# A fused two-layer attention kernel: start, attention tail and last loop ordered by hand, a late query division, and copies and normalisations moved between engines

## The diff under test

- Loads: the rows of the input come in three parts (0 to 3, 4 to 7, 8 to 15), the modulation weights in two; the q and k norm weights come as one row and are spread by a matmul with ones; the projection weights and the last eight input sequences are issued by SyncE. The sine's table load is issued ahead of the first square.
- Head: POOL makes the input's reciprocal roots by a power instead of VectorE's Newton steps, and seeds `vpad`; VectorE and POOL each make half of the rotary table; ScalarE squares and sums sequences 8 to 15 row by row (`accum_out`).
- Ramp: steps -8 to -1 are replaced by a list written by hand on each engine. Sequences 0 to 5 take turns with two banks (`front_bank`); the early scores use two more (`score_bank`); `qk` has four buffers. VectorE normalises sequence 0, ScalarE masks keys and queries of sequence 1. The second Newton step per head is of higher order (10 operations instead of 12).
- The bias products move from the ramp into steps 10 to 13; the bias split on POOL moves behind the second pair of the feed-forward stage; style, biases and centred weights on VectorE into steps 8, 13 and 14.
- Attention tail: `b_step` is split in `b_first`, `b_input`, `b_rest`, which are laid among the attention's parts; from step 10 on the first weighted values stand ahead of `queries_and_max`.
- Last loop: `qe` is turned undivided and VectorE multiplies `y` by `qrec` out of PSUM (late division), which drops `qx` on POOL and the `y` copy on ScalarE; ScalarE makes `xs4` from `y` with scale and bias, with -mean * rstd from POOL (`nmr3`), for pairs below `DRAIN` = 6, VectorE for the last two; ScalarE copies `hT3` of the first two pairs (`JOIN` = 2).

```diff
+JOIN, DRAIN = 2, U - 2
...
# last loop, POOL
-                    q.tensor_tensor(xs4[(u - 1) % 2][:, :, :], xs4[(u - 1) % 2][:, :, :], wide(rstd3, u - 1), ALU.mult).then_inc(d_xs, 1)
...
-                    q.tensor_tensor(qx[u % 2][:, :, :, :], qe[u % 2][:, :, :, :],
-                                    qrec[u % 2][:, :, :].unsqueeze(3).to_broadcast([128, UNIT, H, DH]), ALU.mult).then_inc(c_qx, 1)
...
+                    if u < DRAIN:
+                        q.tensor_scalar(nmr3[:, pair(u)], mv3[:, pair(u), 0], -1.0, 0.0, ALU.mult, ALU.add)
                     std(u, c_mv, mv3, var3, d_var, rstd3, d_rstd)
+                    if u < DRAIN:
+                        g.wait_ge(d_rstd, u + 1)
+                        q.tensor_tensor(nmr3[:, pair(u)], nmr3[:, pair(u)], rstd3[:, pair(u)], ALU.mult).then_inc(d_nmr, 1)
...
-                    q.tensor_tensor(xs4[u % 2][:, :, :], y[:, pair(u), :],
-                                    mv3[:, pair(u), 0:1].to_broadcast([128, UNIT, D]), ALU.subtract).then_inc(d_xc, 1)
# last loop, ScalarE
+            a.wait_ge(pv_v, V_BIAS)
             for t in c_range():
+                u = t
+                if u == 0:
+                    a.wait_ge(c_xsT, u + 1)
+                    q.activation(flat(hT3[u % 2]), bank[XC_BANK][:, 0:UNIT * T], ACT.Copy).then_inc(c_hT, 1)
...
-                    q.activation(y[:, pair(u), :], bank[Y_BANK][:, 0:UNIT * D].rearrange("p (u f) -> p u f", f=D),
-                                 ACT.Copy).then_inc(c_y, 1)
+                u = t - 4
+                if is_unit(u) and u < DRAIN:
+                    a.wait_ge(d_nmr, u + 1)
+                    wait(a, d_xsT, u - 1)
+                    for j in range(UNIT):
+                        last = q.activation(xs4[u % 2][:, j, :], y[:, UNIT * u + j, :], ACT.Identity,
+                                            bias=nmr3[:, UNIT * u + j:UNIT * u + j + 1], scale=rstd3[:, UNIT * u + j:UNIT * u + j + 1])
+                    last.then_inc(d_xs, 1)
# last loop, VectorE
+                if is_unit(u) and u >= DRAIN:
+                    v.wait_ge(d_rstd, u + 1)
+                    wait(v, d_xsT, u - 1)
+                    v.wait_ge(d_xs, u)
+                    for j in range(UNIT):
+                        b = UNIT * u + j
+                        last = q.tensor_scalar(xs4[u % 2][:, j, :], y[:, b, :], mv3[:, b, 0:1], rstd3[:, b:b + 1], ALU.subtract,
+                                               ALU.mult)
...
-                if is_unit(u):
+                if is_unit(u) and u >= JOIN:
                     v.wait_ge(c_xsT, u + 1)
...
+                    q.tensor_tensor(y[:, pair(u), :].rearrange("p u (h d) -> p (u h) d", d=DH),
+                                    bank[Y_BANK][:, 0:UNIT * D].rearrange("p (g d) -> p g d", d=DH),
+                                    qrec[u % 2][:, :, :].rearrange("p u h -> p (u h)").unsqueeze(2).to_broadcast([128, UNIT * H, DH]),
+                                    ALU.mult).then_inc(c_y, 1)
# TensorE, the ramp
+            input_turned(0)
+            input_turned(1)
+            e.wait_ge(pv_a, A_QKV)
+            queries_keys_values(0)
+            queries_keys_values(1)
+            input_turned(2)
+            first_modulations()
+            input_turned(3)
+            queries_keys_values(2)
+            queries_keys_values(3)
+            prepare_modulations()
+            prepare_hidden(w1_n)
+            input_turned(4)
+            queries_and_keys(0)
+            queries_keys_values(4)
+            input_turned(5)
+            e.wait_ge(s_kq, 1)
+            e.wait_ge(pv_v, V_MODR)
+            early_scores(0, (0, 1))
+            queries_and_keys(1)
+            e.wait_ge(pv_a, A_W1)
+            prepare_hidden(w3_n)
+            queries_keys_values(5)
+            e.wait_ge(s_kq, 2)
+            e.wait_ge(s_max, 2)
+            early_scores(1, (0,))
+            e.wait_ge(pv_a, A_W3)
+            queries_and_max(0)
+            e.wait_ge(s_max, 4)
+            early_scores(1, (1,))
+            queries_and_keys(2)
+            e.wait_ge(s_qTm, 1)
+            prepare_outputs()
# TensorE, the attention loop
-            for t in range(FIRST, LAST_A):
-                if t >= B - 2:
-                    b_step(t - B, t % 2)
+            for t in range(LAST_A):
                 round_(t, 0)
+                if t == B - 1:
+                    b_first(t - B, t % 2)
+                    b_input(t - B, t % 2)
                 projection(t - 2)
                 token_major(t - 1)
+                if t >= B:
+                    b_first(t - B, t % 2)
                 queries_and_keys(t + 3)
                 input_turned(t + 6)
+                if B - 6 <= t < B - 3:
+                    prepare_biases(t - (B - 6))
+                if t == B - 3:
+                    prepare_centred()
+                if t == B - 2:
+                    b_input(t - B, t % 2)
                 round_(t, 1)
                 projected_turned(t - 2)
                 queries_keys_values(t + 6)
+                if t >= B - 6:
+                    weighted_values(t, 0)
+                if t == 0:
+                    e.wait_ge(pv_a, A_DONE)
                 queries_and_max(t + 1)
-                weighted_values(t, 0)
+                if t < B - 6:
+                    weighted_values(t, 0)
+                if t == B - 1:
+                    b_rest(t - B, t % 2)
                 weighted_values(t, 1)
+                if t >= B:
+                    b_input(t - B, t % 2)
+                    b_rest(t - B, t % 2)
                 attended(t - 1)
# ScalarE, end of its ramp list
+            def square_sums_of_rows():
+                a.wait_ge(ld_x, 16)
+                for b in range(MID_B, B):
+                    q.activation(big[:, b, :], xin[:, b, :], ACT.Square, scale=D ** -0.5, accum_out=ms[:, b:b + 1]).then_inc(pv_a, 1)
```

More of the change, by code:

```diff
@@ new lines, in back, with b_first @@
+            def back(t, c):
+                if is_unit(t):
+                    e.wait_ge(b_ff, FC * t + c + 1)
+                    if c == 0:
+                        wait(e, b_fg, t)
+                        if at(t, 0):
+                            e.wait_ge(s_p, NC * B)
+                    last = q.matmul(bank[F_BANK][:, 0:UNIT * T], w2T[:, c, :], ff[c][:, :], start=c == 0, stop=c == FC - 1)
+                    if c == FC - 1:
+                        last.then_inc(b_fm, 1)
+            def b_first(t, p):
+                back(t, 0)
+                hidden(t, p, 0)
@@ new lines, in _ @@
+            a.wait_ge(pv_v, V_MOD)
+            modulated_input(0)
+            modulated_input(1)
+            input_squares(slice(HEAD_B, MID_B), ld_mid)
+            angles()
+            squares(0)
+            queries_keys(0)
+            values(0)
+            squares(1)
+            queries_keys(1)
+            modulated_input(2)
+            values(1)
+            modulated_input(3)
+            squares(2)
+            queries_keys(2)
+            values(2)
+            first_modulations()
@@ new lines, in _ @@
+            squares(3)
+            queries_keys(3)
+            values(3)
+            input_normed(4)
+            input_normed(5)
+            modulated_input(4)
+            weights(P_W1, bank[P_BANK][:, 0:FC * 128], w1T[:, :], 1.0)
+            squares(4)
+            queries_keys(4)
+            values(4)
+            modulated_input(5)
+            keys_and_queries(1)
+            weights(P_W3, bank[P_BANK][:, 0:FC * 128], w3T[:, :], 1.0)
+            squares(5)
+            queries_keys(5)
@@ L1366, in _ @@
+            keys_apart(2)
+            queries(2)
+            square_sums(5)
+            seeds(5)
+            b_fed, b_first, b_rest = blocks_vector(v)
+            for t in range(LAST_A):
                 rowmax(t + 2, 0, 0)
@@ L1403, in _, with first_modulations @@
             last.then_inc(pt, 1)
[L1404 to L1407 removed]
+            def first_modulations():
+                e.wait_ge(ld_ada, 16)
+                for c in range(2, 6):
+                    last = q.transpose(bank[2][:, (c - 2) * 128:(c - 1) * 128], ada_n[:, c, :], ident[:, :])
@@ new lines, in prepare_centred, with early_scores @@
+            def prepare_centred():
+                e.wait_ge(s_kq, B)
+                q.matmul(bank[T_BANK][:, 0:3 * D], centre[:, :], lin[:, :, :].rearrange("p c f -> p (c f)"), start=True,
+                         stop=True).then_inc(pt, 1)
+            def early_scores(b, rs):
+                for f in range(2):
+                    for r in rs:
+                        for i in range(2):
+                            row = 32 * (2 * (1 - r) + i)
+                            rows = slice(row, row + 32)
+                            last = q.matmul(score_bank(b, r, i)[:, f * 2 * T:(f + 1) * 2 * T], qTs[b % 2][rows, f, :],
+                                            kBD[b % NKB][rows, f, :, :].rearrange("p a t -> p (a t)"), start=True, stop=True)
+                            if f == 1:
```

(1 more changed line is left out.)

779 lines of the change are left out of this document (470 added, 309 removed).

## The program it belongs to

```
# layer 0, per sequence (16 heads of 8 features)
h = rmsnorm(x) * w * (1 + scale_msa) + shift_msa        # modulated by cond @ ada_w.T
q, k, v = split(h @ qkv_w.T); q, k = rmsnorm per head, 3-d rotary on 6 of 8 features
x = x + g_msa * (softmax(q k^T / sqrt(8)) v @ proj_w.T + proj_b)
h2 = rmsnorm(x) modulated
x = x + g_mlp * ((silu(h2 @ w1.T) * (h2 @ w3.T)) @ w2.T)      # 341 hidden features
# layer 1, per sequence
xn = layernorm(x); q = softmax over the 8 features of a head (xn Wq + bq)
k = softmax over tokens (xn Wk + bk); v = xn Wv + bv
y = q (k^T v) per head
x = x + cond * (silu(layernorm(y) modulated by cond) @ out_W + out_b)
```

## The kernel as it stood

| | us |
|---|---|
| median of 2 runs | 249.75 (248.10 to 251.39) |
| the profiled execution | 250.07 |
| its span, first to last instruction | 247.7 |

### Profiler output for the unedited kernel

How to read it: one execution, slowest core, us unless ns; L and a number is a source line. 1 busy time by engine, 2 the same in 40 slices (tenths; PEclk the granted TensorE clock), 3 DMA queues, 4 the chain that set the end, 5 groups by cost and what they waited for, 6 DMA issues and landing times.

```text
span 247.7 us, 5865 instructions
## 1 busy us (share of the span) xinstructions
PE 202.4 (82%) x1984; PEld 152.2 (61%) x1984; DVE 167.9 (68%) x505; ACT 125.5 (51%) x325; POOL 150.3 (61%) x374
## 2 busy tenths in 40 slices
PE   3527469998999999999888889969999679998743
PEld 2414136556777777777666667757887457786531
DVE  7667533666787979797966514358989278889731
ACT  0544520114777777777655565533343036787540
POOL 5033697245979696977798333053632247999972
PEclk9999999999999999999999999999999799999975
DMA  6770000000000000000000000000000000001012
GB/s 146 200 255 1 0 1 0 0 3 1 3 0 3 4 3 4 1 3 3 3 3 1 3 4 0 3 0 0 4 0 1 1 0 0 3 4 43 21 42 64
DMA packets 10166, 5.13 MB, mean 21 GB/s; under 512 B 3277, under 2 KB 10010, under 8 KB 10010
## 3 DMA queue, kind: packets, MB, share of 16 engines
q1 hardware_dynamic: 4378, 3.23, 4.0%
q10 hardware_dynamic: 5760, 1.54, 2.7%
HBM read 3.72 MB, written 1.05 MB: 19 GB/s over the span
## 4 chain that ended last, share of the span: by engine, by line
PE 54%; DVE 14%; POOL 12%; issue 5%; ACT 2%; POOLq 0%; ACTq 0%; DVEq 0%
PE bank L1456 11%; DVE qkpad L1286 8%; PE bank L1465 7%; PE bank L1544 6%; PE bank L1521 5%; PE bank L744 4%; PE bank L734 4%; PE bank L733 4%; PE bank L1488 2%; POOL rstd L457 2%; PE bank L720 2%; POOL qx L487 2%; POOL xs L510 2%; POOL res L498 2%; PE bank L1556 2%
## 5 line engine op out<-in xcount | busy, mean ns | idle before, releaser
L1286 DVE TENSOR_REDUCE qkpad<-bank 128x4 f32<-128x512 f32 x64 | 41.1, 685 | 15.4 <-PE bank L1456 14.8
L1069 ACT ACTIVATE probs<-bank 128x512 f32<-128x512 f32 x64 | 34.7, 595 | 23.2 <-PE bank L1465 23.1
L1456 PE MATMUL bank<-kBD,qTs 32*128 32x256 f32 x256 | 41.0, 441 | 4.9 <-DVE qkpad L1286 4.1
L1465 PE MATMUL bank<-qTm,kBD 32*128 32x128 f32 x512 | 38.1, 288 | 1.1 <-ACT probs L1069 1.1
L1456 PEld LDWEIGHTS bank<-kBD,qTs 32*128 32x128 f32 x256 | 25.5, 206 | 12.6 <-DVE qkpad L1286 8.2
L1465 PEld LDWEIGHTS bank<-qTm,kBD 32*128 32x128 f32 x512 | 31.9, 190 | 2.1 <-ACT probs L1069 1.6
L957 POOL TENSOR_TENSOR partner<-qk,rope 128x96 f32<-128x96 f32 x32 | 14.1, 463 | 20.9 <-ACT qk L1111 20.8
L1488 PE MATMUL bank<-ident,qkpad 128*128 128x128 f32 x96 | 18.3, 306 | 5.8 <-POOL qkpad L1004 3.4
L1521 PE MATMUL bank<-qkvT,hT 128*128 128x384 f32 x32 | 18.2, 658 | 3.3 <-ACT hT L1086 3.3
L1488 PEld LDWEIGHTS bank<-ident,qkpad 128*128 128x128 f32 x96 | 12.1, 155 | 13.9 <-issue 8.8
L529 ACT ACTIVATE th<-bank 128x256 f32<-128x256 f32 x24 | 9.2, 385 | 18.9 <-PE bank L720 8.8
(11 more groups left out here) (221 smaller groups left out, 535.2 us busy)
## 6 DMA issues: line engine op xcount, KB each, us to landing
gate<-in_cond_dram SPq DMA_DIRECT2D x1, 1024.0 KB, 5.6
out_dram<-res SPq DMA_DIRECT2D x8, 128.0 KB, 1.8
xin<-in_x_dram ACTq DMA_DIRECT2D x1, 768.0 KB, 7.6
ada_n<-in_L_cond_ada_w_dram ACTq DMA_DIRECT2D x1, 384.0 KB, 3.2
xin<-in_x_dram ACTq DMA_DIRECT2D x1, 256.0 KB, 4.1
w_n<-in_L_cond_w_dram SPq DMA_DIRECT2D x2, 128.0 KB
qkv_n<-in_L_cond_qkv_w_dram SPq DMA_DIRECT2D x1, 192.0 KB, 4.0
w_n<-in_L_cond_w_dram SPq DMA_DIRECT2D x1, 170.5 KB
```

The lines of the kernel that those rows point to most:

```text
L1069: q.activation(probs[2 * r + i][:, :, :, :].rearrange("p f a t -> p (f a t)"), bank[E_BANK[i]][:, :], ACT.Exp, scale=SCALE).then_inc(s_p, 1)
L1286: q.tensor_reduce(out_, bank[S_BANK[i]][:, :].rearrange("p (f a t) -> p f a t", f=2, a=2), X_AXIS, ALU.max, negate=True).then_inc(s_max, 1)
L1456: last = q.matmul(bank[S_BANK[i]][:, f * 2 * T:(f + 1) * 2 * T], qTs[b % 2][rows, f, :], kBD[b % NKB][rows, f, :, :].rearrange("p a t -> p ...
L1465: last = q.matmul(bank[E_BANK[i]][:, (2 * f + k) * T:(2 * f + k + 1) * T], kBD[t % NKB][rows, f, k, :], qTm[t % 2][rows, f, :], start=True ...
```

## Expected

The prediction saw five stages in a row, each with another limit. Gains of 16.6 (head and ramp, step 0 included) + 1.0 + 3.0 + 3.3 + 4.2 = 28.1 us took 250.07 to 222.0 us, range 215 to 229, with rivals 212 to 232.

## On the chip

The kernel now needs 14.2% less time.

| | before | after |
|---|---|---|
| median, us | 250.69 (246.43 to 252.15, 10 runs) | 212.56 (211.94 to 212.96, 11 runs) |
| profiled execution, us | 250.07 | 212.65 |
| its span, us | 247.7 | 210.9 |

The ratio after to before is 0.8576, 95% interval 0.8552 to 0.8600. The profiled executions differ by 37.4 us where 28.1 were forecast. By the ratio the change is worth 35.3 us (212.56 / 0.8576 = 247.9 us before); in which stage the profiled execution before spends its 2 us more is not known, as no trace of a shorter one was kept.

What follows compares the result with a forecast made beforehand.

Steps and rivals of the forecast that it cites:

- rival (c): Ramp: TensorE's clock rises within it, 5 to 7 us more gained, 216 us; chance 0.12.
- Head: Start to first input transpose: rows loaded and normalised sooner, transpose at 8.7 us instead of 16.61; 7.9 us off.
- Ramp: First input transpose to round (0, 0): hand-written order, 28.6 us of TensorE work at its slower durations; 9.6 us off.
- The two terms: Step 0 loses 0.9 us to leftover ScalarE and VectorE work; the attention loop gains 1.0 us.
- Attention tail: Steps after the attention loop: split feed-forward steps fill the exponentials' waits, two thirds of TensorE's 4.66 us idle; 3.0 us off.
- Passage: Into the last loop: the copy of two rows ends some 1.7 us sooner and the clock holds; 3.3 us off.
- The 1.4 us for the clock: Passage into the last loop: with the gap down to 0.6 us the clock should hold, giving back some 1.4 us.
- Last loop and end: POOL relieved, VectorE late next in full steps at about POOL's pace, gain in steps not full; 4.2 us off.
- The term of 2.8 us for POOL's seven steps: Last loop, 209.0 to 237.9 us: 28.9 us become 26.1 by VectorE's sum with 1.5 for waits.
- The 0.5 us for the steps before: Last loop's earlier steps: the query's transpose no longer waits for sum, reciprocal and POOL; 0.5 us off.
- the 0.9 us for the last pair: End of the last loop: last pair normalised in one pass instead of two; 0.9 us off.
- Rival (b): Last loop: VectorE takes POOL's place at 4.25 us plus waits a step, none of 4.2 us comes, 226 us; chance 0.10.

Runs made afterwards that it cites:

- new_gap_more: Kernel after, with the projections of sequences 1, 3 and 5 each waiting for ScalarE's values of sequences 0, 2 and 4: 214.28 us, ratio 0.8665.
- new_fill_head: Kernel after, with 8 filler transposes ahead of the first input transpose and 3 ahead of the first projection: 213.08 us, ratio 0.8661.
- old_fill_wait: Kernel before, with 72 filler transposes in head and ramp gaps, 32 of them in the wait for POOL's keys and queries: 244.41 us, ratio 0.9847.
- new_tail_undone: Kernel after, with the first feed-forward steps whole and ahead of the rounds of steps 14 to 17 again: 218.99 us, ratio 0.8807.
- new_join_undone: Kernel after, with VectorE copying the first two units' rows into the last loop again, ScalarE none: 214.47 us, ratio 0.8662.
- old_fill_head: Kernel before, with 20 filler transposes on TensorE in its head, ahead of the first input transpose: 250.55 us, ratio to before 1.0195.

## Afterwards

### Why the prediction was off

The forecast was 222.0 us with a range of its own from 215 to 229, and 212.6 us lies below that range. It lies within the wide one, 212 to 232, by 0.6 us, and only because rival (c) had been let in; that is more luck than knowledge. Of the signs named, the first joint round came at 29.62 us, not 36 to 43, the projections were fast before it, and full steps of the last loop took 3.91 us, not 4.2 to 4.4. The passage without a gap of 1 us and without a lower clock came as said.

**Head, 7.9 forecast, 7.3 measured.** Right. The rows land in time for the square at 5.62 us, ahead of it the table load, which lies in the wait. POOL's power took 1.02 us for four columns, not the 0.70 us of the two-column row:

```profile
4.33 1.28 ACT L1159 ACT_TABLE_LOAD   x1 [4.33 <-issue]
...
5.62 0.63 ACT L1162 ACTIVATE res<-xin 128x512 f32<-128x512 f32 x1
...
7.26 1.02 POOL L1018 TENSOR_TENSOR rstd_x<-ms,minus_half 128x4 f32<-128x4 f32 x1 [0.54 <-DVE ms L1409]
```

The next activation follows the load at once (4.33 + 1.28 = 5.61), so this trace has 1.28 us for it and not the about 2.66 us that the Trainium skill, page "ScalarE: Activation LUTs", section "What ACT_TABLE_LOAD costs", gives for a switch with its drain.

**Ramp, 9.6 forecast, 20.0 measured: the step that failed.** The prediction put all 28.6 us of TensorE's work "at the slower of TensorE's durations", and of the clock it said "I let it rise at the same place". It rose at 14 us, ahead of most of the ramp's work. That was rival (c), given 0.12 and priced at 5 to 7 us more, in the time 216 us. What it was worth, from the rows: the stretch from 14.91 to 19.25 us takes 4.3 us, and 5.7 at the lower clock (new_gap_more, 15.48 to 22.10 us, less one wait): 1.4 us. The next takes 3.9 and 5.7 us (new_fill_head): 1.8 us. The last, 23.15 to 29.62 us, was never seen slow; its pieces sum to 5.4 us, and to 9.6 us by the durations of the old ramp: an estimate of 4.2 us, and of 3.7 if the last four weight transposes stay beside VectorE's work. Together 6.9 to 7.4 of the 10.4 us missed. The other 3.0 to 3.5 us lie in the list itself: pieces back to back take less than single ones (two projections 2.90 us where I counted 3.30). The 2.1 us of waits were not too many, as TensorE idles 4.5 of the 20.3 us. This remainder isn't divided further.

What I held against (c), "from 41 to 57 us TensorE was nearly always busy and yet slow", was a true reading, and old_fill_wait showed most of the stretch slow again although TensorE came to it at the higher clock. The mistake was to carry it over to other work. What sets the two apart stays open. The old stretch is half scores of 32-row groups, where the new ramp has only transposes, projections and small modulation products ahead of its rise; but the old kernel also ran from 34.22 to 41.48 us without a gap and without a score, and no faster at its end. The Trainium skill, page "TensorE: Matmul & The Clock Gate", section "What's actually happening", says that the clock is throttled by default and activity releases it. The new ramp and all runs with fillers agree; the old stretch, busy 14.34 of 15.40 us from 41.48 us on and slow to its end, does not, and here the measurement decides: that busy stretch did not bring the clock up.

**Steps 0 to 13, 0.1 forecast with step 0, -0.1 measured.** The two terms were each off by about 1.6 us in opposite directions, and that the sum fits is luck; step 0 lost nothing, the later steps gained nothing. No run isolates them. TensorE's work in steps 1 to 13 grew from 73.2 us (of 78.8) to 76.5 (of 79.7), so most of the bias products did go into idle time.

**Attention tail, 3.0 forecast, 3.3 measured.** Right in size, and supported by new_tail_undone, whose other waits make 2.8 us. TensorE is idle 1.1 us there now, of 4.7 before.

**Passage, 3.3 forecast, 4.2 measured, 3.3 with the third pair as border.** The copy's place gives 1.5 to 1.9 us of it, as new_join_undone shows. The 1.4 us for the clock came too: the five pieces behind the copy take 2.65 us (161.74 to 164.39) where they took 4.18 (193.93 to 198.11). But not for the reason named: the clock held with the old gap as well.

**Last loop and end, 4.2 forecast, 2.2 measured, 3.1 with that border.** From the third pair's projection to the drain, before and after:

```profile
202.97:222.88 19.91, 18.98 (x130) 15.38 (x129) 16.85 (x67) 15.09 (x44) 16.28 (x30) 1.00 0.00 1
169.26:187.95 18.69, 18.32 (x130) 15.37 (x129) 17.32 (x71) 15.56 (x46) 11.22 (x26) 1.00 0.01 2
```

That POOL was late in full steps was right. TensorE waited there for its `qx`:

```profile
220.67 0.44 PE L720 MATMUL bank<-ident,qx 128*128 128x128 f32 x2 [0.17 <-POOL qx L487]
```

The change took this wait out and the full step of the earlier trace rows went from 4.29 to 3.91 us, the stretch from 19.91 to 18.69. What was wrong is who comes next: I put VectorE there, at 4.25 us a step, but TensorE's own work, 3.91 us a step, is the floor now, and VectorE fits beside it. POOL lost 5.1 us of work in this stretch and the stretch only 1.2: TensorE's idle time fell from 0.93 to 0.37 us, and its busy time from 18.98 to 18.32, since a piece behind a wait shows longer (0.44 us for the transpose above, 0.38 without a wait). The drain gives 1.9 us: 24.82 us before, 22.95 after. The term of 2.8 us for POOL's seven steps came out at 3.0 (28.9 and 25.9 us, from power to power); that fits although it was summed from VectorE's operations, which is luck. The mis-sized terms are the small ones. The 0.5 us for the steps before is -0.3 (8.3 us between the powers at 200.70 and 209.00 us, 8.6 after), and the 0.9 us for the last pair is 0.4 (9.8 us from the last power to the end, 9.4 after). By the runs about 0.6 us of the stage are the division's; the last two pairs' place can't be told from nothing; the rest is not assigned. Rival (b), VectorE in POOL's place, is out as well.

### What to carry to other kernels

Price each stage by TensorE's durations in it, and ask separately at which of its two clocks the new order will run: another order of the first microseconds moved the rise by over 40 us here, and a later wait lost it again. When a change relieves the late engine of a stage, the gain ends where the next one is full: take that from the whole row of the window, TensorE included. Choose as borders events whose own waits the change doesn't touch. Cheap filler transposes in idle time are a good probe for the clock, and in a drain they are a small gain of their own.

### What the runs showed of the hardware

- In these traces the granted-clock column reads 1.00 until its first recorded fall, even when durations are those of 1.2 GHz: 1.65 us for a projection at 54.24 us in the earlier trace rows, 1.00 in the earlier trace rows; old_fill_head, with a first fall at about 20 us, shows the same later pieces at 0.50.
- Sixteen score matmuls of 32 rows by 256 columns, over four row groups, took 1.15 us; eight over two groups took 1.13 us in the same trace, and 2.09 and 2.07 us at the lower clock. So four groups overlap as well as two.
- The same wait of 2.27 us ahead of the same product was followed by a lower clock in the kernel before and not in new_join_undone.
